# Who sends the broadcasts of modulation rows, and where in the queue

## What was changed

SyncE issues the three broadcasts of pairs 1, 2 and 3; ScalarE keeps the stores only. In SyncE's order pair 1's broadcast (the gates) stands in front of pair 3's matrix, pair 2's behind `wq1`, pair 3's behind `wo1`. SyncE waits for each store to land before it issues the broadcast, and whatever follows in its order is issued later. Pair 3's sums are copied to a buffer of their own (`otok`'s second half), and ScalarE's waits for earlier stores before it overwrites a buffer are adapted.

```diff
-ROWS_TO_ALL0 = {11: 1, 13: 2, 29: 3}
...
-        modraw = [raw[:, 0, :], raw[:, 1, :], spare, spare, spare, spare]
+        modraw = [raw[:, 0, :], raw[:, 1, :], spare, otok[:, 1, 0:HALF], spare, spare]
...
             sp.dma_start(maskk_f[:, :], t["maskk"]).then_inc(ld["consts"], 16)
+            rows_to_all(sp, 1)
             load_pair(3)
             sp.dma_start(wk1[:, :, :], chunks(t["wk1"])).then_inc(ld["kvq1"], 16)
             sp.dma_start(wq1[:, :, :], chunks(t["wq1"])).then_inc(ld["kvq1"], 16)
+            rows_to_all(sp, 2)
             sp.dma_start(wv1[:, :, :], chunks(t["wv1"])).then_inc(ld["kvq1"], 16)
             for r in range(REP):
                 sp.dma_start(wo1[r * STRIP:(r + 1) * STRIP, :, :], t["wo1"][r * P:(r + 1) * P, :].rearrange("(g n) m -> n g m", n=STRIP))\
                     .then_inc(ld["wo1"], 16)
-
+            rows_to_all(sp, 3)
             sp.wait_ge(s_wlo, CH)
...
-                if n > 2:
-                    act.wait_ge(ld[f"put{n - 1}"], 16)
+                if n > 3:
+                    act.wait_ge(ld["put2" if n == 4 else "put4"], 16)
...
-                if u in ROWS_TO_ALL0:
-                    rows_to_all(act, ROWS_TO_ALL0[u])
                 if u == 20:
                     raw_values("pv0.0", 0)
+            act.wait_ge(ld["put1"], 16)
             raw_values("pv0.1", 1)
```

## The program it belongs to

```
mod = (silu(c) @ wmod).reshape(B, 6, 1, -1)
sa, ca, ga, sb, cb, gb = mod[:, 0..5]
ga = (2 * (ga >= 0) - 1) * maximum(abs(ga), 0.25)      # gb in the same way
h = layernorm(x) * (1 + ca) + sa
x = x + ga * attn(h)
h = layernorm(x) * (1 + cb) + sb
x = x + gb * ffn(h)      # layer 0: base_W, a router, 8 low-rank experts
```

## Where the time went without the edit

| what | value |
| --- | --- |
| time, median of 3 runs | 225.59 us (225.09 to 225.93) |
| the profiled execution's own time | 225.89 us |
| its span, slowest core (core 1) | 223.8 us |
| spans of all cores | 219.5 to 223.8 us |
| TensorE busy / VectorE / ScalarE / GpSimd | 89% / 53% / 42% / 36% |
| granted TensorE clock of core 1, mean | 0.960 of full speed |
| slices 7 to 10 of 40, TensorE busy in tenths | 9, 6, 4, 9 |
| slices 9 to 12 of 40, granted clock in tenths | 9, 6, 5, 9 |
| first products of pair 3's sums | 67.3 us |
| gate broadcast, layer 0: issue to landing | 11.6 us |
| SyncE's issue of the two halves of pair 3's matrix | from 36.4 us |

### One profiled run, no edit

How to read it: one execution, slowest core, us unless ns; L and a number is a source line. 1 busy time by engine, 2 the same in 40 slices (tenths; PEclk the granted TensorE clock), 3 DMA queues, 4 the chain that set the end, 5 groups by cost and what they waited for, 6 DMA issues and landing times. The chain is left out here.

```text
span 223.8 us, 3841 instructions; the slowest of 8 cores (219.5 to 223.8 us)
## 1 busy us (share of the span) xinstructions
PE 199.2 (89%) x1430; PEld 133.6 (60%) x1430; DVE 118.7 (53%) x343; ACT 93.2 (42%) x177; POOL 79.9 (36%) x110
## 2 busy tenths in 40 slices
PE   3879999964999999998899699989898899899994
PEld 3745674422434568977697587565565556547782
DVE  2612897661339089589841476556776421137442
ACT  4914775514376221200212443468646368611110
POOL 7700003200089966404310000607999900113400
PEclk9999999996599999999999859999999999999999
DMA  7997795899930550190159000037000020000002
GB/s 167 268 293 274 249 324 182 242 254 236 213 114 3 129 203 0 29 346 0 50 104 346 23 0 3 0 62 267 4 0 3 1 95 3 0 3 0 0 0 94
DMA packets 13907, 25.64 MB, mean 115 GB/s; under 512 B 2029, under 2 KB 5121, under 8 KB 13890
## 3 DMA queue, kind: packets, MB, share of 16 engines
q1 hardware_dynamic: 13146, 23.82, 35.2%
q10 hardware_dynamic: 744, 1.59, 3.1%
HBM read 24.34 MB, written 0.54 MB: 111 GB/s over the span
## 5 line engine op out<-in xcount | busy, mean ns | idle before, releaser
L794 ACT ACTIVATE PR<-K 128x512 f32<-128x512 f32 (+2 forms) x48 | 24.2, 527 | 14.6 <-PE K L1549 14.1
L929 DVE TENSOR_REDUCE mpad<-X 128x1 f32<-128x512 f32 x32 | 20.8, 686 | 14.8 <-PE X L1223 14.8
L1526 PE MATMUL X<-KS,QS 96*128 96x512 f32 (+1 forms) x64 | 21.9, 405 | 5.0 <-DVE mpad L1067 4.2
L699 ACT ACTIVATE PR<-K 128x512 f32<-128x512 f32 x32 | 18.6, 598 | 15.2 <-PE K L1241 7.6
L1067 DVE CUSTOM_DVE_ANT_0 war<-X,maskq 128x384 f32<-128x384 f32 (+3 forms) x32 | 15.0, 489 | 12.7 <-PE X L1526 12.6
L1547 PE MATMUL K<-QS,KS 128*128 128x512 f32 (+2 forms) x48 | 18.8, 414 | 0.0
L1067 DVE CUSTOM_DVE_ANT_0 wqk<-X,maskq 128x512 f32<-128x512 f32 (+3 forms) x32 | 15.0, 489 | 6.3 <-PE X L1526 6.2
L1241 PE MATMUL K<-QS,KS 128*128 128x512 f32 x32 | 15.9, 512 | 1.6 <-ACT QS L645 1.6
L1526 PEld LDWEIGHTS X<-KS,QS 96*128 96x128 f32 x64 | 11.8, 211 | 8.7 <-DVE mpad L1067 7.4
L1155 PE MATMUL K<-ident 128*128 128x128 f32 x64 | 11.0, 329 | 3.4 <-POOL mpad L477 3.4
L513 POOL TENSOR_TENSOR wo<-wo,gate 128x512 f32<-128x512 f32 (+1 forms) x5 | 6.3, 1276 | 21.6 <-DMA gate<-mod_rows 21.6
(11 more groups left out here) (285 smaller groups left out, 444.7 us busy)
## 6 DMA issues: line engine op xcount, KB each, us to landing
wmod<-in_wmod SPq DMA_DIRECT2D x10, 1024.0 KB, 11.6
wmod<-in_wmod SPq DMA_DIRECT2D x4, 512.0 KB, 8.9
x<-in_x SPq DMA_DIRECT2D x4, 256.0 KB, 3.5
wbase<-in_wbase SPq DMA_DIRECT2D x1, 1024.0 KB, 13.4
wq<-in_wq SPq DMA_DIRECT2D x1, 1024.0 KB, 15.1
wo<-in_wo SPq DMA_DIRECT2D x4, 256.0 KB, 12.8
wmod<-mod_rows ACTq DMA_DIRECT2D x2, 512.0 KB, 7.4
wbase<-in_wW SPq DMA_DIRECT2D x1, 1024.0 KB, 5.3
```

Of the source, the lines that this page charges most:

```text
L699: act.activation(pr_slots[:, u % PR_SLOTS, :], bank(f"e0.{u}")[:, :], ACT.Exp).then_inc(drain(f"e0.{u}"), 1)
L794: act.activation(PR[:, kh % 2, o:o + w], bank(f"e1.{u}")[:, 0:w], ACT.Exp, scale=HD1 ** -0.5)\
L929: dve.tensor_reduce(maxima_of(s % 2, 0)[:, qt, k:k + 1], bank(job)[:, :], AX.X, ALU.max).then_inc(drain(job), 1)
L1526: mm = pe.matmul(bank(job)[:, o:o + w], QS[0:STACK, g, pr, tq, :], KS[0:STACK, 2 * g + k, 0:w], start=True, stop=True)
```

## Forecast, written ahead of the run

Layer 0's attention was taken as bound by ScalarE's wait for small stores to land, which no engine needs for its work; 5.1 us idle plus 3.1 us clock gave 8.2 us, less 0.5, so 217.9 us, range 214.5 to 222.0.

## Timing with the edit

Change in run time: -3.6%.

The kernel after takes 217.73 us (217.14 to 219.36, 4 runs), against 225.76 us for the kernel before in the same rounds: a ratio of 0.9644, 95% interval 0.9568 to 0.9721, so 3.6% faster. Its profiled execution took 217.35 us, with a span of 215.2 us on its slowest core (core 1 again; all cores 212.8 to 215.2 us), 8.6 us less than the 223.8 us before. In some executions of any of these kernels one die runs at a lower clock: the time of such an execution and the spans of that die's cores are left out of all comparisons here.

What follows compares the result with a forecast made beforehand.

Steps and rivals of the forecast that it cites:

- GpSimd's part: GpSimd's work behind the gates, 18.1 us, ending at 80.5 just before the first normalisation; a limit that could take part of the gain.
- The sum: Layer 0's attention: 5.1 us idle plus 3.1 us lower clock, 8.2 us off TensorE's path, carried through to the end.
- The clock term: TensorE's products of 52 to 60 us in layer 0's attention would take about 3.1 us less at full clock.
- The idle term: TensorE's idle time of 3.55 + 1.58 = 5.1 us between 48 and 56 us in layer 0's attention would go.
- The store and the gates: With pair 3's matrix held behind them, the gates' store lands in 2 to 3 us, their broadcast by 48 to 51.
- The requirement itself: If everything comes 8 us earlier, the gates must land by about 54 us for GpSimd; predicted to hold.
- Pair 3's later matrix: Issued some 7 us later, landing near 57, sums starting about 59; may cost a microsecond, 0.5 us taken off.
- The way to the other side: Gates' store still takes 10 us, TensorE waits about 6 us for pair 3's matrix; about 227 us; slower given 0.05.

## Afterwards

### Why the prediction was right, and where its steps were off

**The main cause.** In the kernel before, ScalarE stood still in layer 0's attention until two 4 KB stores had landed (4.62 and 2.37 us on the slowest core), and TensorE, without exponentials, stood 3.55 and 1.58 us and then ran at the lower clock, 0.50 to 0.54 of full speed. The change moves these waits to SyncE, and it brings the gates to GpSimd at 48.7 instead of 62.3 us, so that nothing else takes the waits' place. The time fell from 225.8 to 217.7 us. The runs show that neither half is enough. With one such wait of 4.3 us put back on ScalarE, and all transfers left as they were, the ratio to the kernel before was 0.993 (224.9 us) in place of 0.964. With ScalarE free of the waits but the broadcasts behind all weights in SyncE's queue, the gates landed at 68.3 us, TensorE stood 2.8 and 9.4 us for GpSimd's part, and the kernel took 232.5 and 234.9 us, more than before. There the gates came 6 us later than in the kernel before. That gates at 62.3 us would have kept back nearly the whole gain wasn't run; it is worked out: GpSimd's 18.1 us behind them end at 80.4 us, just where they ended before.

**The sum.** The prediction took 5.1 us of idle time and 3.1 us of lower clock from the slowest core, 8.2 us less 0.5, and forecast 217.9 us in a range of 214.5 to 222.0. Core 1's span fell by 8.6 us and the time by 8.0. Both terms are real. The wait put back cost the attention 5.4 us (median of the cores, from the store's issue to the output projection, 29.6 against 24.2 us), of which 2.0 us came back when TensorE made products that nobody needs during the wait and kept its clock. The clock term was too small, since it stopped at 60 us, while the clock was at 0.68 on average from 60 to 64 us as well, worth 4.00 x 0.32 = 1.3 us. The idle term was a little too large, since it took TensorE to be never idle afterwards, and 0.65 us of the 12 us from 48 to 60 us are still idle; and nothing had to be taken off for a later matrix. With these the sum is 5.1 - 0.65 + 3.1 + 1.3 = 8.9 us, and the attention on core 1 got 8.7 us shorter. That the forecast came within 0.2 us of the time is in part luck: with these terms the sum is 8.9 us in place of 7.7, while the time fell by 8.0, and the time of the slowest core also hangs on a later fall of the clock, in layer 1 (0.72 between 120 and 130 us on core 1 after the change), that the sum doesn't have.

**The store and the gates.** The prediction had the gates' store land in 2 to 3 us once the matrix of the next pair of modulation vectors (pair 3, 2 MB) is held back behind it, and the gates by 48 to 51 us. The store took 1.66 us, and GpSimd began at 48.69 us. With only that matrix held back and ScalarE still issuing the broadcasts, the first wait was gone as well, but the second was 3.27 us and the gates came at 56.5 us on the core shown, and a third wait of 2.4 to 3.4 us opened on three cores at the next pair's store; a core's span fell by 2 us only.

**GpSimd's part was told as a risk and was half of the matter.** The prediction has GpSimd end its 18.1 us behind the gates "just before the first normalisation needs GpSimd", as something that could take a part of the gain. This reading is wrong by a little, and it matters: GpSimd was already level with the attention. On the slowest core it finished 0.9 us after VectorE had its numbers ready, on five of eight cores it was late, and on core 5, where ScalarE's waits were short, TensorE stood 1.95 us for it. When TensorE's waits in the kernel before were filled with products, the clock stayed at 1.00 on five cores, but the kernel took 227.0 us as before, with 3.11 us of new waiting in front of the first normalisation on the slowest core. I had expected 221 to 223 us of that run, so I had not seen how close this second limit was. The requirement itself, gates by about 54 us, was right and was met.

**Pair 3's later matrix.** The prediction took off 0.5 us in case TensorE would wait for it. It didn't: its sums start at 58.8 us with no idle time before them, though the matrix is issued 6.7 us later.

**The way to the other side** was that the store stays slow even with the matrix held back. It did not happen: hardly anything else was in the core's DMA queues then, and the DMA engines' busy share was 0.03 on core 1 between 40 and 44 us. The buffer of its own for pair 3's sums plays no part: without it the kernel takes 218.0 us.

### What to carry to other kernels

A wait in front of a DMA issue belongs on an engine that has nothing else to do; on an engine that feeds TensorE it costs its length and then the clock again, here 5.4 us of the attention for a wait of 4.3 us. But look at who waits for that DMA's data too, on every core and not only on the slowest: where its chain ends together with what the first wait holds up, a cure of the wait alone should give little (keeping the clock up in the waits gave nothing here), and a worse place in the queue makes the kernel slower. Count small stores that meet no load today as well: when bulk loads are sent later, one of them can become the next wait. Put small stores and the loads that depend on them in front of the bulk loads.

### What the runs showed of the hardware that was not expected

- The landing of a 512 KB broadcast, from its issue to GpSimd's first product with it, differed with its place among the loads: 6.0 us in front of pair 3's matrix (42.71 to 48.69), 14.1 us behind all weights (54.20 to 68.32), 9.9 us from ScalarE's queue beside the matrix (46.63 to 56.50).
- Where the clock fell, TensorE had stood idle, and full DMA engines alone didn't lower it: with a DMA share of 0.97 to 1.01 it stayed at 1.00 in the kernel after, and with a share of 0.92 to 1.06 and one idle stretch of 3.22 us it fell to 0.50. The Trainium skill, TensorE: Matmul & The Clock Gate, section What's actually happening, has the lower of the two levels as the idle state of this clock, 1.2 of 2.4 GHz. By that rule, the traces agree: 0.50 was the lowest level that these stretches show, each time behind idle time.
- The length of an idle stretch alone didn't settle it: behind 2.21 us the clock stayed at 1.00 on one core (the run with only the matrix held back, core 5), and behind 1.67 us it fell to 0.83 and 0.75 on another (the kernel before with its waits filled, core 6).
- Products whose results are overwritten kept TensorE's clock: with them it stayed at 1.00 through a ScalarE wait of 4.31 us on the slowest core.
